# A graph network on one core: indicator rows of the source lane stored once and loaded per cell, running counts made together, ranking and staircase by products

## What was changed

1. The summing stage lays its source indicators out by cell and GpSimd's queue stores them to memory (64 KB a cell). The attention stages no longer compare source lanes: for each cell that they count they load that cell's rows, on the queue that loads their other tables, into two buffers. One compare a step is left instead of two.
2. The running counts of a half step, which lay between other VectorE work, are made one after the other; the softmax work of a step stands ahead of those of the first half.
3. The ranking finds places by matrix products over an order with edges across partitions, with the base offsets split into bytes, and writes each tile's places with a predicated copy.
4. The block staircase counts by products, keeps only destination ends, and shares its turns between VectorE and ScalarE.
5. In the second attention the linear part of the score is added by VectorE instead of by a product.

```diff
+        hot_src_dram = dram("hot_src_by_cell", [CELLS, P, 2 * P], BF16)
...
-                        step(nc.vector.tensor_copy(tile[:], s_i[:]))
-                        step(nc.vector.tensor_tensor(hit[:], tile[:].unsqueeze(1).to_broadcast([P, NT, CHUNK]),
-                                                     lane[:, 0:NT].unsqueeze(2).to_broadcast([P, NT, CHUNK]), ALU.is_equal))
-                        step(nc.vector.tensor_reduce(count[:], hit[:], AX.X, ALU.add))
-                        dve.sem_inc(counted, 1)
...
+                        dve.wait_ge(loaded[0], 32)
+                        step(v.tensor_single_scalar(tile_i[:], s_i[:], 7, op=ALU.arith_shift_right))
+                        v.tensor_copy(tile_f[:], tile_i[:]).then_inc(tiled, 1)
+                        dve.wait_ge(turned, 1)
+                        step(v.tensor_copy(tile[:], place_p[:, 0, 0:CHUNK]))
+                        for t in range(NT):
+                            v.tensor_scalar(hit[:, t, :], tile[:], float(t), None, ALU.is_equal).then_inc(hits, 1)
+                        dve.wait_ge(counted, 1)
+                        step(v.tensor_tensor_scan(upto[:], ones[0:rows_q, 0:1].to_broadcast([rows_q, CHUNK]), in_column[:, 0:CHUNK], 0.0,
+                                                  ALU.mult, ALU.add))
...
                         dve.wait_ge(summed, 1)
...
-                        with dve.Fori(0, NT // 5) as i:
-                            for q in range(5):
-                                v = i * 5 + q
-                                nc.vector.tensor_tensor_scan(
-                                    run[:, bass.ds(v, 1), :].rearrange("p a e -> p (a e)"), ones[:, 0:1].to_broadcast([P, CHUNK]),
-                                    hit[:, bass.ds(v, 1), :].rearrange("p a e -> p (a e)"), base[:, bass.ds(v, 1)],
-                                    ALU.mult, ALU.add).then_inc(scanned, 1)
-                        dve.wait_ge(scanned, NT)
-                        step(nc.vector.tensor_tensor(run[:], run[:], hit[:], ALU.mult))
-                        step(nc.vector.tensor_reduce(place[:], run[:].rearrange("p v e -> p e v"), AX.X, ALU.add))
-                        nc.vector.tensor_copy(rec[:, :, 3], place[:]).then_inc(filled, 1)
...
+                        step(v.scalar_tensor_tensor(first_i[:], upto[:], ahead[:], in_column[:, 0:CHUNK], ALU.add, ALU.subtract))
+                        for q in range(QUADS):
+                            at = slice(32 * q, 32 * q + 32)
+                            step(v.tensor_scalar(bytes_i[at, :], first_i[at, :], 8 * q, 255, ALU.arith_shift_right, ALU.bitwise_and))
+                        v.tensor_copy(bytes_h[:], bytes_i[:]).then_inc(split, 1)
...
+                        dve.wait_ge(hits, NT)
+                        for t in range(NT):
+                            dve.wait_ge(made, t + 1)
+                            if t > 0:
+                                dve.wait_ge(placed, t)
+                            v.copy_predicated(place[:], hit[:, t, :].bitcast(mybir.dt.uint16), place_p[:, t % 2, 0:CHUNK]
+                                              ).then_inc(placed, 1)
+                        dve.wait_ge(turned_back, 1)
...
+                        for t in range(NT):
+                            pe.wait_ge(hits, t + 1)
+                            for lo, hi in PIECES:
+                                ins = nc.tensor.matmul(in_column[:, lo:hi], to_tile[:, t, :], hit[:, t, lo:hi], start=t == 0, stop=t == NT - 1)
+                        ins.then_inc(counted, 1)
...
+                        for t in range(NT):
+                            if t >= 2:
+                                pe.wait_ge(placed, t - 1)
+                            for lo, hi in PIECES:
+                                nc.tensor.matmul(place_p[:, t % 2, lo:hi], earlier[:], hit[:, t, lo:hi], start=True, stop=False)
+                            if t == 0:
+                                pe.wait_ge(spread, 1)
+                                pe.wait_ge(split, 1)
+                            for lo, hi in PIECES:
+                                ins = nc.tensor.matmul(place_p[:, t % 2, lo:hi], of_tile[:, t, :], bytes_h[:, lo:hi], start=False, stop=True)
+                            ins.then_inc(made, 1)
...
+                @block.gpsimd
+                def _(pool):
+                    def step(i, s):
+                        J = i * RS + s
+                        pool.wait_ge(hot_made, J + 1)
+                        pool.dma_start(hot_src_dram[bass.ds(J * BODY, BODY), :, :].rearrange("c p e -> p c e"),
+                                       hot[:, s, :, :, :].rearrange("p c e g -> p c (e g)")).then_inc(hot_kept[s], 16)
+                    run(pool, step)
...
-                            nc.scalar.copy(ends[:, :, bass.ds(J * TB, TB)],
-                                           rows[:, s, :, D + 1:D + 3].rearrange("p t q -> p q t")).then_inc(ends_taken, 1)
+                            nc.scalar.copy(ends[:, bass.ds(J * TB, TB)], rows[:, s, :, D + 2]).then_inc(ends_taken, 1)
...
-                            v.tensor_tensor(hot[:, s, :, :], lane_h[:], loc_h[:, s, :].unsqueeze(1).to_broadcast([P, P, TB]),
+                                dve.wait_ge(hot_kept[s], i * 16)
+                            v.tensor_tensor(hot[:, s, :, :, :], lane_h[:],
+                                            loc_h[:, s, :].rearrange("p (b g) -> p b g", g=2).unsqueeze(2).to_broadcast([P, BODY, P, 2]),
...
-                    for b in range(BCB):
-                        step(v.tensor_scalar(less[:], ends[:], cell[:, b:b + 1], None, ALU.is_lt))
-                        step(v.tensor_reduce(k_b[:, b:b + 1], less[:], AX.X, ALU.add))
...
-                    step(v.memset(s_t[:], 0.0))
-                    for t in range(1, NT + 1):
-                        step(v.tensor_scalar(hit[:], blk[:], float(t * NT), None, ALU.is_ge))
-                        step(v.tensor_tensor(s_t[:], s_t[:], hit[:], ALU.add))
+                        v.tensor_scalar(below[:, b, 0:WIDE + 1], cells[:], ends[:, b:b + 1], None, ALU.is_gt).then_inc(below_made, 1)
+                    dve.wait_ge(k_summed, 1)
...
+                    step(v.tensor_tensor(past[:], blk[:].unsqueeze(2).to_broadcast([P, BCB, NT]),
+                                         firsts[:].unsqueeze(1).to_broadcast([P, BCB, NT]), ALU.is_ge))
+                    step(v.tensor_reduce(s_t[:], past[:], AX.X, ALU.add))
...
-                        for q in range(2):
-                            step(v.tensor_scalar(R[:, b, :, q, :], R[:, b, :, q, :], tiles[:, q, b:b + 1], None, ALU.subtract))
-                        dve.sem_inc(rows_made, 1)
-                    for i, (b, g, q) in enumerate(turns):
-                        dve.wait_ge(turned, i + 1)
-                        to = block_loc[:, q, :].rearrange("p (c g) -> p c g", g=2)[:, b * P:(b + 1) * P, g]
-                        v.tensor_copy(to, pT[i % 4][:, 0:P]).then_inc(freed, 1)
...
+                        v.tensor_scalar(R[:, b, :, :], R[:, b, :, :], tile[:, b:b + 1], None, ALU.subtract).then_inc(rows_made, 1)
+                        if b > 0:
+                            keep(b - 1)
+                    keep(BCB - 1)
...
+                    for i in range(1, len(turns), 2):
+                        act.wait_ge(turned, i + 1)
+                        nc.scalar.copy(place_of(*turns[i]), pT[i % 4][:, 0:P]).then_inc(freed_a, 1)
...
+                                ins = nc.tensor.matmul(k_p[:, q * BCB + b:q * BCB + b + 1], below[:, g, b * P + q:(b + 1) * P + q],
+                                                       ones_h[:], start=g == 0, stop=g == G4 - 1)
...
+                            frm = several(block_cell[0:1, bass.ds(J * BBODY + count_from, BBODY)], EngineType.SP, CELLS)
+                            if not (isinstance(i, int) and J < 2):
+                                sp.wait_ge(counted, (J - 1) * n_halves)
+                            sp.sem_inc(seen_free, 1)
+                            for q, k in enumerate(frm):
+                                sp.dma_start(hot_s[:, j % 2, q, :, :].rearrange("p e g -> p (e g)"),
+                                             hot_src_dram[bass.ds(k, 1), :, :].rearrange("a p e -> p (a e)")).then_inc(hot_s_in[j % 2], 16)
...
-                        def open_cells(i, j, half):
+                        def chain(i, j, half):
 
                             J, r = i * 8 + j, j % 2
                             dve.wait_ge(counted, J * n_halves + half + 1)
                             if half == 0 and not (isinstance(i, int) and J < 2):
                                 dve.wait_ge(stored[r], (i * 4 + j // 2) * (16 * BBODY))
-                        def add_cell(i, j, q):
-                            J, r = i * 8 + j, j % 2
-                            if not (isinstance(J, int) and J == 0 and q == 0):
-                                dve.wait_ge(chained, J * BBODY + q)
```

(133 more changed lines are left out.)

273 lines of the change are left out of this document (152 added, 121 removed).

## What the kernel has to compute

```python
# layer 0: sum of messages by source
out0 = segment_sum(exp(-w)[:, None] * x[dst], src)
# layers 1 and 2: attention over the edges, softmax by destination
scores = einsum("ehd,ehd->eh", Q[dst], K[src]) / sqrt(D_H) + edge_features @ We.T + be   # layer 1
e      = leaky_relu(x_l[src] + x_r[dst], 0.2) @ att                                      # layer 2
out    = segment_sum(exp(scores - segment_max(scores)[dst]) / denom[dst] * V[src], dst)
# layer 3: two mean aggregations over the same edges, by source
h = relu((segment_sum(x[dst], src) / deg + x) @ W1 + b1)
h = (segment_sum(h[dst], src) / deg + h) @ W2 + b2
```

## Where the time went without the edit

| | |
|---|---|
| median of 3 runs | 4695.05 us (4693.29 to 4698.69) |
| the profiled execution | 4697.92 us, span 4696.1 us |
| TensorE, matmul / weight load | 2523.8 us (54%) / 1798.4 us (38%) |
| VectorE | 2528.4 us (54%) |
| ScalarE | 661.4 us (14%) |
| GpSimd | 2534.2 us (54%) |
| DMA | 537.42 MB, mean 114 GB/s |

### One profiled run, no edit

One profiled execution on the slowest core, in us unless ns is written; L12 is line 12 of the kernel. 1 busy time (PEld: TensorE's weight loads), 2 busy tenths in 40 slices (PEclk: granted clock), 3 DMA queues, 4 the chain that ended last, 5 costly groups with the idle time before them and its releaser, 6 DMA issues. The chain is left out here.

```text
span 4696.1 us, 74557 instructions
## 1 busy us (share of the span) xinstructions
PE 2523.8 (54%) x19171; PEld 1798.4 (38%) x19172; DVE 2528.4 (54%) x5017; ACT 661.4 (14%) x1473; POOL 2534.2 (54%) x2522
## 2 busy tenths in 40 slices
PE   0044333333336534666666665266666676665798
PEld 0033333332325523445455444144444444443232
DVE  8662111111147755777777775566666676667101
ACT  0011111111125400111111111011111111111000
POOL 0067777777720006777777773276666666663000
PEclk9955555555555555665655665556666555666899
DMA  0155344333335425555555552144333333332854
GB/s 22 36 161 138 123 129 129 126 123 124 110 74 104 83 38 149 143 142 143 142 142 143 143 145 61 36 106 102 94 100 95 98 97 98 96 95 60 293 174 162
DMA packets 532548, 537.42 MB, mean 114 GB/s; under 512 B 213345, under 2 KB 369879, under 8 KB 532173
## 3 DMA queue, kind: packets, MB, share of 16 engines
q1 hardware_dynamic: 243292, 289.80, 21.2%
q0 software_dynamic: 81072, 115.82, 11.5%
q10 hardware_dynamic: 208000, 130.01, 9.3%
HBM read 377.41 MB, written 159.59 MB: 114 GB/s over the span
## 5 line engine op out<-in xcount | busy, mean ns | idle before, releaser
L1415 POOL DMA_INDIRECT rows<-nodes_xl,id_slot x832 | 841.7, 1012 | 562.4 <-issue 245.9
L1415 POOL DMA_INDIRECT rows<-nodes_kv,id_slot x832 | 847.3, 1018 | 342.0 <-issue 252.7
L748 POOL DMA_INDIRECT msg_by_src<-message,place_slot x832 | 829.3, 997 | 264.1 <-issue 252.8
L701 PE MATMUL picked<-X,hotT 128*128 x1664 | 373.2, 423 | 633.0 <-issue 395.4
L1770 PE MATMUL counts_p<-hot_blocks 128*128 128x128 bf16 x2080 | 540.0, 412 | 308.2 <-DVE running_counts L1611 303.9
L701 PEld LDWEIGHTS picked<-X,hotT 128*128 128x128 f32 x1664 | 360.2, 331 | 647.2 <-issue 647.2
L1611 DVE SCALAR_TENSOR_TENSOR running_counts<-running_counts,same_block,counts_p 128x128 f32<-128x128 f32 x1040 | 358.2, 344 | 342.2 <-PE counts_p L1770 240.2
L656 DVE TENSOR_TENSOR message<-picked,w_dst 128x512 f32<-128x512 f32 x104 | 71.9, 692 | 789.6 <-ACT message L721 751.8
L1814 PE MATMUL sums<-parts,hot 128*128 128x68 bf16 (+1 forms) x4992 | 324.1, 251 | 321.7 <-DVE parts L1595 321.7
L1770 PEld LDWEIGHTS counts_p<-hot_blocks 128*128 128x128 bf16 x2080 | 281.3, 149 | 477.5 <-DVE running_counts L1611 327.4
L1814 PEld LDWEIGHTS sums<-parts,hot 128*128 128x128 bf16 x4992 | 313.0, 167 | 364.2 <-issue 364.2
(11 more groups left out here) (380 smaller groups left out, 3758.6 us busy)
## 6 DMA issues: line engine op xcount, KB each, us to landing
adjacency<-running_counts ACTq DMA_DIRECT2D x1040, 64.0 KB
loc_all<-loc_by_cell SPq DMA_DIRECT2D x104, 512.0 KB
hotT<-hotT_by_step SPq DMA_DIRECT2D x208, 256.0 KB, 2.9
hot<-hot_by_step SPq DMA_DIRECT2D x208, 256.0 KB, 3.0
blocks<-adjacency SPq DMA_DIRECT2D x40, 1280.0 KB, 11.2
hot_by_step<-hot ACTq DMA_DIRECT2D x104, 256.0 KB, 2.0
hotT_by_step<-hotT ACTq DMA_DIRECT2D x104, 256.0 KB, 2.2
rows<-msg_by_src SPq DMA_DIRECT2D x312, 68.0 KB
```

The costliest lines, as they stand in the source:

```text
L701: ins = nc.tensor.matmul(picked[:, s, 2 * q + g, :], hotT[:, s, 2 * q + g, :], X[:, bass.ds(n, 1), :].rearrange("p a c -> p (a c)"), start ...
L748: pool.indirect_dma_start(out=msg_dram, out_offset=bass.IndirectOffsetOnAxis(ap=ids[:, s, t:t + 1], axis=0), in_=rows[:, s, t, :], in_offs ...
L1415: pool.indirect_dma_start(out=rows[:, j, t, :], out_offset=None, in_=table, in_offset=bass.IndirectOffsetOnAxis(ap=ids[:, j, t:t + 1], axis=0)
```

## Measured

The kernel now needs 5.9% less time.

The changed kernel takes 4421.28 us (median of 8 runs, 4416.71 to 4425.51) against 4698.18 us of the kernel before in the same session: a ratio of 0.9411, 95% interval 0.9401 to 0.9421. It is 277 us faster, where 164 us were forecast. The profiled execution has a span of 4409.6 us.

The account below looks back on a forecast made before the run. Bounds: ranking a VectorE chain, summing its transfers, first attention GpSimd's issue, second TensorE and VectorE waiting for each other. Terms -75 - 22 + 25 + 3 - 95 = -164 gave 4531 us, range 4430 to 4650.

Parts of the forecast that it names:

- The step that failed first: Second attention: one compare of two goes, count rows lie denser, serial counts return part; -95 us of 227 us.
- serial running counts give part of it back: Second attention: making running counts serially loses part of the gain from compare and denser rows; inside the -95 us.
- VectorE's saved compares buy nothing in the first attention and the loads cost a little, +3 us: First attention: GpSimd issues gathers back to back, so saved compares gain nothing; 416 loads of 64 KB cost +3 us.
- the ranking falls by 75 us: Ranking at the start: sums move to TensorE, leaving 25 compares and 25 predicated copies, 1.0 us each; about -75 us.
- the block staircase falls by 22 us: Block staircase: loses its 50 tiny steps, half its turns and the one-row tail; about -22 us.
- the summing stage, which stores the rows, rises by 25 us: First summing stage: writes 27 MB of indicator rows through transfer engines it already waits for; +25 us.
- The feared case: Both attentions wait 1 us in each of 208 steps (+208), summing loses 50, second attention gains nothing: 4856 us; slower 0.10.

## Review

### Why the prediction was wrong: direction and stages right, both attentions mis-sized

The forecast was 4531 us, with 4430 to 4650 as its range; the kernel takes 4421.28 us. The main cause of the gain is the second attention, 162.7 of the 286.5 us by which the profiled spans differ. There VectorE compares once a step instead of twice and the moving rows of the count products lie denser, since they are loaded; the denser rows are the larger part (134 us against 69 us when each was put back alone in the old order of VectorE's work, 74 against 59 in the new). The ranking gives another 89.9 us.

**The step that failed first: one compare of two goes, the rows lie denser, serial counts give part of it back, so 95 us are taken of 227 us that the second attention's gathers stand idle more than the first's.** The place was right, the size was wrong, and so was the sum it was taken from: 316 and 89 us count the pause of GpSimd before each stage's first gather (start, length, and in brackets the idle time before it):

```profile
3020.04 0.94 POOL L1415 DMA_INDIRECT rows<-nodes_xl,id_slot  x1 [142.36 <-ACT id_slot L1432]
...
1777.02 0.94 POOL L1415 DMA_INDIRECT rows<-nodes_kv,id_slot  x1 [88.66 <-ACT id_slot L1432]
```

Within the stages the gathers waited beyond issue 174.1 and 0.6 us. Of the 174.1 us the change left 38.5: 136 us of wait went where 95 were taken, and the stage fell by 162.7 us.

A count product took 412 ns with a moving operand of every 8th or 12th element and 279 ns with every 2nd. In the second attention twelve products a step and 104 steps make 0.133 x 1248 = 166 us of TensorE, in a loop in which VectorE waits for products and TensorE for running counts. The end of that loop is GpSimd: a buffer of gathered rows comes free when VectorE has weighed it, and VectorE comes to the weighing late. In the changed kernel the second attention's gathers waited

```profile
  issue: 238.7, 783
  ACT id_slot L1553: 144.6, 25
  DVE mixed L1704: 31.2, 24
```

and in the kernel before

```profile
  issue: 245.9, 775
  ACT id_slot L1432: 188.2, 35
  DVE mixed L1586: 128.2, 22
```

(us in total, times; "mixed" is the weighing, the row of "id_slot", the ids that ScalarE prepares, holds the pause before the first gather as well). The wait for the weighing fell by 97 us and that for the ids, without the pause, by 39 (from 45.9 to 7.3), which is most of the 162.7 us. With the old order, the second compare and the old stride all put back the weighing wait was 129.7 us again, that for the ids 43.5 us, and the stage took 1354.1 us. Taking only the stride away from that state brought it to 1251.7 us (-102), only the compare to 1317.2 us (-37), both to 1183.0 us (-171). So the denser rows are the larger part of it, the compare the smaller. Putting the order of before back into the changed kernel cost 4.6 us: once the loop is short the order hardly matters in this stage.

Another difference is the granted TensorE clock, on average 0.61 in the second attention before and 0.69 after, between its levels of 1.2 GHz (0.5) and 2.4 GHz (1.0). It did not set the pace before: from 3200 to 4200 us it lay between 0.55 and 0.68 in stretches of 100 us, and each stretch had 65 or 66 gathers. Two of them (busy us and instructions of TensorE, its weight load, VectorE, ScalarE and GpSimd, then clock, DMA share and GB/s):

```profile
3200.00:3300.00 100.00, 66.27 (x560) 42.89 (x559) 68.71 (x155) 13.18 (x30) 65.33 (x65) 0.65 0.39 98
...
3800.00:3900.00 100.00, 69.67 (x562) 44.44 (x559) 68.76 (x156) 13.17 (x30) 65.17 (x66) 0.55 0.39 97
```

What the higher clock gives the changed kernel was not run apart.

On dense rows the Trainium skill bears, "SBUF — State Buffer", in its section "Door 1: The DMA port swizzle": successive reads within one 16-byte line run at full rate and each crossing to a new line costs. The trace agrees: a step of 16 or 24 bytes took 412 ns a product, a step of 4 bytes 279 ns.

**That serial running counts give part of it back: wrong in sign, as far as was run.** Serial counts and softmax work ahead of them were put back only together. With the weighing ahead of the running counts, the buffers come free sooner: with compare and old stride put back GpSimd waited 78.6 us for the weighing in the new order and 129.7 us in the old. In the long loop, with compare and old stride, the new order shortened the second attention from 1354.1 to 1257.7 us. It hides 96 us of what compare and stride would cost together; that is the most likely reason why the two did not add up when put back in the new order (59 and 74 us, together 79).

**That VectorE's saved compares buy nothing in the first attention and the loads cost a little, +3 us: wrong, -34.6 us.** The premise held: GpSimd issues gathers back to back there. But it was read as if the gather had a fixed length. Its median is 944 ns in both kernels and its mean fell from 1018 to 983 ns, 847.3 to 817.9 us in sum, which is 29 of the 34.6 us. A gather that begins while one of VectorE's compares runs is longer. The timeline of the kernel before, VectorE:

```profile
2166.29 1.28 DVE L1633 TENSOR_TENSOR hot_blocks<-lane_b,block_loc 128x1024 bf16<-128x1024 bf16 x2
...
2176.12 1.28 DVE L1633 TENSOR_TENSOR hot_blocks<-lane_b,block_loc 128x1024 bf16<-128x1024 bf16 x2
```

and GpSimd (start, length in us):

```profile
2164.39 0.94 POOL L1415 DMA_INDIRECT rows<-nodes_kv,id_slot  x1 [0.30 <-issue]
2165.64 0.98 POOL L1415 DMA_INDIRECT rows<-nodes_kv,id_slot  x1 [0.30 <-issue]
2166.92 1.47 POOL L1415 DMA_INDIRECT rows<-nodes_kv,id_slot  x1 [0.30 <-issue]
2168.70 0.95 POOL L1415 DMA_INDIRECT rows<-nodes_kv,id_slot  x1 [0.30 <-issue]
...
2176.19 1.43 POOL L1415 DMA_INDIRECT rows<-nodes_kv,id_slot  x1 [0.30 <-issue]
```

The two gathers that began while a compare ran took 1.47 and 1.43 us, the others 0.94 to 0.98, also the one that was under way when the first pair of compares started.

The timelines of the whole stage say the same. Summed over its 832 gathers, the time above 0.944 us was about 61 us before and 31 us after. Before, 110 gathers began while a compare ran and hold 33 us of it, 0.30 us on average; after, 47 hold 8 us. Another 101 in either kernel began while one of two subtractions of VectorE ran (they split the weighed rows into bf16 parts) and hold 28 and 21 us. Gathers that were under way when a compare started, and had begun beside no such instruction, kept the 0.94 us (28 before, 67 after).

Yet the number of compares is not all of it. With a second compare put back in the new order 106 gathers began under a compare, but 94 of them in its last 0.35 us, and they took only 0.09 us more on average: the mean of all gathers was 980 ns. In the old order with one compare 60 gathers took 0.33 us more on average (mean of all 998 ns), with two 104 took 0.33 us more (1019 ns). What the order changes most is how late in a compare a gather begins: in the kernel before, with some 0.5 us of a compare left it took 0.40 us more, with 0.1 us left nothing more. Why the new order brings the gathers late was not isolated.

The Trainium skill, "SBUF — State Buffer", section "Who interferes with whom", says that a VectorE instruction with two SBUF inputs contends with a GpSimd instruction that reads SBUF. The trace agrees: the gathers, which read their ids from SBUF, were lengthened where they began under the compares and the two subtractions of the split, all with both inputs in SBUF, 60 of the 61 us before.

**That the ranking falls by 75 us: right in mechanism, 15 us short.** One predicated copy took 1.03 us (1.0 estimated) and 25 of them 25.7 us. The compares took 0.36 us each and the products ran beside VectorE's work; the stage ended at 75.9 instead of 165.8 us. Where the 15 us more lie was not isolated.

**That the block staircase falls by 22 us and the summing stage, which stores the rows, rises by 25 us: right.** They measured -25.3 and +24.4. In the summing stage VectorE waits for transfers of rows, 62.3 us in 200 us with the store; without store and loads the stage took 301.5 us, as long as before (302.2 us).

**The feared case, loads that make every step of the attentions wait, did not come.** Without the loads and the store the attentions took 1206.8 and 1182.1 us, against 1208.4 and 1178.4 us with them. The 1040 loads of 64 KB (68 MB; 66 MB had been reckoned) are hidden there.

Open: with compare, stride and order all put back the second attention is 13 us longer than before (1354.1 against 1341.1 us, one profiled execution each). What then still differs is the linear part of the score, now added by VectorE, and the loads; the loads cost nothing measurable in the short loop, and neither was run by itself in the long one.

### What to carry to other kernels

Where two engines take turns in a loop, read what the limiting engine waits for at its end (here GpSimd for the weighing), and price every member of the loop, the layout of a product's operand too: storing an indicator once in a dense layout was worth more through the products than through the compare that it saved. Two ways of relieving one loop need not add, as here: undo them one by one, from either end, before giving each its price. A stage that seems bound by an engine's issue rate may still shorten if that engine's instructions vary in length; compare their mean with their median.

### What the hardware showed that was not expected

- The count product of 128 columns took 396 to 443 ns at the old stride in the second attention, and 217 to 331 ns with every second element.
- A GpSimd gather of 128 rows had a median of 0.94 us and took up to 1.47 us where it began while a bf16 compare of 128x1024 ran; a gather already under way was not lengthened by a compare that started beside it. In the first attention its mean moved between 980 and 1019 ns by the number and placing of VectorE's compares.
- In the second attention the second compare lengthened the gathers whatever the order of the counts: 830.8 to 855.0 us in the new order, 822.4 to 838.7 us in the old.
